# Expert ranks of one routing batch: eight small products replaced by two, over running sums made on VectorE

**Trace summary.** How to read it: one execution, slowest core, us unless ns; L and a number is a source line. 1 busy time by engine, 2 the same in 40 slices (tenths; PEclk the granted TensorE clock), 3 DMA queues, 4 the chain that set the end, 5 groups by cost and what they waited for, 6 DMA issues and landing times. The chain is left out here.

```text
span 3282.9 us, 98847 instructions
## 1 busy us (share of the span) xinstructions
PE 3102.7 (95%) x35236; PEld 2455.0 (75%) x35237; DVE 1982.7 (60%) x6084; ACT 1528.8 (47%) x4954; POOL 1054.7 (32%) x1515
## 2 busy tenths in 40 slices
PE   2999999999999999976999999979999999979999
PEld 2888888888888888865988989856666666646667
DVE  2666666666666666644444444438878888853332
ACT  1444444444444444432333333328777888742222
POOL 1223333333333333323000000037777888820000
PEclk9999999999999999987999999969999999979999
DMA  7000000000000000012111111100111000000000
GB/s 135 9 9 18 18 19 19 17 18 18 19 18 18 17 19 19 16 72 77 41 42 41 41 42 41 42 25 23 45 47 33 20 19 21 19 5 18 19 22 19
DMA packets 85956, 96.55 MB, mean 29 GB/s; under 512 B 22114, under 2 KB 77156, under 8 KB 85336
## 3 DMA queue, kind: packets, MB, share of 16 engines
q1 hardware_dynamic: 67240, 55.42, 6.2%
q0 software_dynamic: 18352, 36.22, 4.0%
HBM read 57.47 MB, written 33.82 MB: 28 GB/s over the span
## 5 line engine op out<-in xcount | busy, mean ns | idle before, releaser
L1235 ACT ACTIVATE hT<-bank,wb 128x128 f32<-128x128 f32 x816 | 225.8, 375 | 432.1 <-ACTq L1231 432.1
L1345 PE MATMUL bank<-shared,hT 128*128 x1632 | 301.5, 335 | 0.0
L1618 DVE TENSOR_REDUCE nm<-bank 128x3 f32<-128x384 f32 x512 | 260.1, 549 | 62.8 <-PE bank L1772 62.6
L106 POOL TENSOR_TENSOR ln_ve<-ln_mv,consts 128x1 f32<-128x1 f32 x192 | 36.5, 190 | 774.9 <-POOLq L105 774.9
L1437 POOL DMA_INDIRECT shared<-yslots,yrows x64 | 69.3, 1082 | 660.0 <-POOLq L1142 640.5
L1345 PEld LDWEIGHTS bank<-shared,hT 128*128 128x128 f32 x1632 | 261.5, 190 | 16.6 <-issue 0.2
L501 ACT ACTIVATE shared<-bank,nmax 128x128 f32<-128x128 f32 x768 | 269.4, 398 | 3.2 <-ACTq L498 2.5
L1492 ACT ACTIVATE ex<-bank 128x384 f32<-128x384 f32 x512 | 222.0, 485 | 85.0 <-PE bank L1784 83.5
L1784 PE MATMUL bank<-shared,kp 32*128 32x384 f32 x1024 | 238.0, 540 | 3.7 <-ACT ex L1492 3.3
L1328 PE MATMUL bank<-zT,wb 128*128 128x128 f32 x1632 | 212.1, 280 | 2.9
L1328 PEld LDWEIGHTS bank<-zT,wb 128*128 128x128 f32 x1632 | 195.1, 194 | 17.1 <-issue 17.1
(11 more groups left out here) (338 smaller groups left out, 7444.6 us busy)
## 6 DMA issues: line engine op xcount, KB each, us to landing
zt<-zslots SPq DMA_DIRECT2D x136, 96.0 KB, 1.9
yslots<-yt SPq DMA_DIRECT2D x136, 96.0 KB, 1.6
out<-ob SPq DMA_DIRECT2D x16, 366.0 KB
shared<-in_moe_w SPq DMA_DIRECT2D x1, 4608.0 KB, 15.0
moe_w<-in_a SPq DMA_DIRECT2D x5, 582.0 KB
shared<-in_a SPq DMA_DIRECT2D x5, 576.0 KB
moe_w<-in_moe_w SPq DMA_DIRECT2D x2, 1152.0 KB
zslots<-zrow,slot_ids POOLq DMA_INDIRECT x128, 2.4
```

The lines of the kernel that those rows point to most:

```text
L1235: last = act.activation(hT[p][:, P * m:P * m + P], ps[2 * p + i][:, P * k:P * k + P], ACT.Gelu_apprx_tanh, bias=wb[p][:, F + HF + m:F + HF ...
L1345: last = pe.matmul(ps[4 + p][:, 0:D], hT[p][:, P * m:P * m + P], w2[:, bass.ds(e * (MT * D) + m * D, D)], start=(m == 0), stop=(m == MT - 1))
L1618: v.tensor_reduce(out=nm[x % 2][:, at:at + 3], in_=ps[i][:, 0:N3].rearrange("p (n j) -> p n j", j=P), op=ALU.max, axis=AX, negate=True).th ...
```

**Timings so far.**

| what | before |
|---|---|
| median of 3 runs | 3286.33 us (3279.75 to 3288.53) |
| the profiled execution | 3285.27 us, span 3282.9 us |
| granted TensorE clock, mean | 0.975 of full speed |
| PE busy over the span | 3102.7 us (95%) |
| DVE busy over the span | 1982.7 us (60%) |
| ACT busy over the span | 1528.8 us (47%) |
| records of L1037 and L1039 on PE | 128 and 128, so 16 in each of the 16 rankings |
| first and last start of L1037 | 227.3 and 1475.9 us |

**Reference program.**

```python
h = _L0_tok_ref(x, itok, ...)                      # embeddings with a gate
h = h + _L0_attn_ref(_layernorm(h), ...)           # 12 heads, relative keys and values
h = h + _L0_ffn_ref(_layernorm(h), ...)            # 8 experts, 2 chosen per token
h = h + _L1_attn_ref(_layernorm(h), ...)
h = h + _L1_ffn_ref(_layernorm(h), ...)
# in _L0_ffn_ref:
logits = x @ gate_w + gate_b
probs = jax.nn.softmax(logits, axis=-1)
topv, topi = jax.lax.top_k(probs, K)               # K = 2
comb = jnp.sum(topv[..., None] * jax.nn.one_hot(topi, E), axis=2)
h = jax.nn.gelu(jnp.einsum('bnd,edf->bnef', x, w1) + b1)
y = jnp.einsum('bnef,efd->bned', h, w2) + b2
ffn_out = jnp.einsum('bne,bned->bnd', comb, y)
```

**Patch.** In the turn in front, `chosen` now also makes `seen`, the running sums of the masks over the four sequences (a copy and three adds, each on the one before). `ranks` is two products: the triangle times `both`, and ones times `seen`, shifted by one sequence, which also gives the total that moves the base. They write the free end of bank 3 (columns from 432 on, behind the query relations), and TensorE issues them after the transposes of the probabilities, right ahead of the products with the relation table. The semaphore of the query relations covers both, and VectorE runs `ranked` after it has waited for it, ahead of the masking of the query relations. TensorE waits for `rank_free` ahead of the value products instead of ahead of the key projection.

```diff
--- before.py
+++ after.py
@@ -242,6 +242,7 @@
             gmax, gsum, ginv = (sb(n, [P, BATCH]) for n in ("gmax", "gsum", "ginv"))
             prob, left, hit, oh1, oh2, both, wt1, wt2, at1, at2, rank = (sb(n, [P, BATCH * E]) for n in (
                 "prob", "left", "hit", "oh1", "oh2", "both", "wt1", "wt2", "at1", "at2", "rank"))
+            seen = sb("seen", [P, BATCH * E])
             back8 = sb("back8", [P, E])
             best = sb("best", [P, BATCH])
             top2, w2s, s2f = (sb(n, [P, 2 * BATCH]) for n in ("top2", "w2s", "s2f"))
@@ -322,6 +323,7 @@
                                                 start=start and g == 0, stop=(g == NGV + NGH), skip_group_check=True)
                 return last
 
+            RANKS = TRIO * QSTEP
             def active(rows):
                 return self.c("active", rows).unsqueeze(1).to_broadcast([rows.stop - rows.start, TRIO, P])
 
@@ -632,9 +634,11 @@
                         v.sem_inc(S["y_free"], -1)
                     norm_apply(v, self.ln, T, h0[:], y[:], S["y_ready"])
 
-                def qr_evac():
+                def qr_evac(ranks_too=False):
                     v.wait_ge(S["qr_ps"], 1)
                     v.sem_inc(S["qr_ps"], -1)
+                    if ranks_too:
+                        ranked()
                     for e in range(2):
                         for h in range(2):
                             last = v.tensor_tensor(sides(qr)[half(e), h], trio(3 + e, half(h))[:, :, 0:P], active(half(h)), ALU.mult)
@@ -718,7 +722,14 @@
 
                 def chosen():
                     one_hot(oh2)
-                    v.tensor_tensor(both[:], oh1[:], oh2[:], ALU.add).then_inc(S["chosen"], 1)
+                    own(v.tensor_tensor(both[:], oh1[:], oh2[:], ALU.add))
+                    v.tensor_copy(seen[:, 0:E], both[:, 0:E])
+                    own(v.tensor_tensor(seen[:, E:2 * E], both[:, 0:E], both[:, E:2 * E], ALU.add))
+                    for j in range(2, BATCH):
+                        last = v.tensor_tensor(seen[:, E * j:E * j + E], seen[:, E * j - E:E * j], both[:, E * j:E * j + E], ALU.add)
+                        if j + 1 < BATCH:
+                            own(last)
+                    last.then_inc(S["chosen"], 1)
 
                 def shares(b):
                     own(v.tensor_tensor(gsum[:], top2[:, 0:2 * BATCH:2], top2[:, 1:2 * BATCH:2], ALU.add))
@@ -735,11 +746,10 @@
 
                 def ranked():
 
-                    v.wait_ge(S["rank_ps"], 1)
-                    v.sem_inc(S["rank_ps"], -1)
-                    own(v.tensor_tensor(by_expert(rank), ps[6][:, 0:BATCH * E].rearrange("p (j e) -> p j e", e=E),
+                    n = BATCH * E
+                    own(v.tensor_tensor(by_expert(rank), ps[3][:, RANKS:RANKS + n].rearrange("p (j e) -> p j e", e=E),
                                         self.slotbase[:].unsqueeze(1).to_broadcast([P, BATCH, E]), ALU.add))
-                    own(v.tensor_tensor(self.slotbase[:], self.slotbase[:], ps[6][:, BATCH * E:BATCH * E + E], ALU.add))
+                    own(v.tensor_tensor(self.slotbase[:], self.slotbase[:], ps[3][:, RANKS + n:RANKS + n + E], ALU.add))
                     v.sem_inc(S["rank_free"], 1)
 
                 def place(b, q):
@@ -831,16 +841,19 @@
                     maxima()
                     if n > 0:
                         add_proj(b - 1)
-                        if j % BATCH == 3 and n >= BATCH:
-                            ranked()
                         norm_statistics(v, self.ln, T, h[:, bass.ds((b - 1) * D, D)])
                     normalise()
                     if n > 0:
                         tail_norm(b - 1, (j - 1) % RING, times if times is not None else (b - 1) // RING)
                     if n + 2 < B:
                         embed(b + 2)
+                    ranking = j % BATCH == 3 and n >= BATCH
                     if n + 1 < B:
-                        qr_evac()
+                        qr_evac(ranks_too=ranking)
+                    elif ranking:
+                        v.wait_ge(S["rank_ps"], 1)
+                        v.sem_inc(S["rank_ps"], -1)
+                        ranked()
                     av_evac()
                     if n + 2 < B:
                         gate()
@@ -931,10 +946,12 @@
                                                  start=False, stop=(k == TRIO - 1), skip_group_check=True)
                         last.then_inc(S["k_ps" if which else "qk_ps"], 1)
 
-                def query_relations():
+                def query_relations(ranking=False):
 
                     pe.wait_ge(S["q_in"], 1)
                     pe.sem_inc(S["q_in"], -1)
+                    if ranking:
+                        ranks()
                     last = relations(pe, relk, lambda e, h: sides(qa, QSTEP)[half(e), h], True)
                     last[1].then_inc(S["qr_ps"], 1)
 
@@ -1033,12 +1050,8 @@
                     pe.wait_ge(S["chosen"], 1)
                     pe.sem_inc(S["chosen"], -1)
                     n = BATCH * E
-                    for j in range(BATCH):
-                        pe.matmul(ps[6][:, n:n + E], self.c("ones"), both[:, E * j:E * j + E], start=(j == 0), stop=(j == BATCH - 1))
-                    for j in range(BATCH):
-                        last = pe.matmul(ps[6][:, E * j:n], self.c("ones" if j else "tri"), both[:, 0:n - E * j],
-                                         start=(j == 0), stop=(j == BATCH - 1), skip_group_check=True)
-                    last.then_inc(S["rank_ps"], 1)
+                    pe.matmul(ps[3][:, RANKS:RANKS + n], self.c("tri"), both[:], start=True, stop=False, skip_group_check=True)
+                    return pe.matmul(ps[3][:, RANKS + E:RANKS + E + n], self.c("ones"), seen[:], start=False, stop=True, skip_group_check=True)
 
                 vrow_T(0)
                 word_proj()
@@ -1057,29 +1070,25 @@
                 def step(b, j, n, _times=None):
                     pe.wait_ge(S["v_in"], 2)
                     pe.sem_inc(S["v_in"], -2)
+                    ranking = j % BATCH == 3 and n >= BATCH
                     scores()
                     if n + 1 < B:
                         y_T()
                     if n > 0:
                         out_proj()
-                    ranking = j % BATCH == 3 and n >= BATCH
-                    if ranking:
-                        ranks()
-
                     def banks_free():
                         if n > 0:
                             pe.wait_ge(S["proj_free"], 1)
                             pe.sem_inc(S["proj_free"], -1)
-                        if ranking:
-                            pe.wait_ge(S["rank_free"], 1)
-                            pe.sem_inc(S["rank_free"], -1)
                     if n + 1 < B:
                         qk_proj(before_k=banks_free)
                     else:
                         banks_free()
                     probs_T()
+                    if ranking and n + 1 == B:
+                        ranks().then_inc(S["rank_ps"], 1)
                     if n + 1 < B:
-                        query_relations()
+                        query_relations(ranking)
                     if n > 0:
                         z_T((j - 1) % RING)
                     if n + 2 < B:
@@ -1098,6 +1107,9 @@
                         v_proj()
                         pe.wait_ge(S["qr_in"], 1)
                         pe.sem_inc(S["qr_in"], -1)
+                    if ranking:
+                        pe.wait_ge(S["rank_free"], 1)
+                        pe.sem_inc(S["rank_free"], -1)
                     values()
                     value_relations()
                 turns(pe, step)
```

**After the run.** The kernel now needs 0.71% less time.

| what | before | after |
|---|---|---|
| median | 3280.99 us of 5 runs (3279.75 to 3288.53) | 3258.49 us of 5 runs (3256.41 to 3266.21) |
| ratio, 95% interval | | 0.9929 (0.9913 to 0.9945) |
| the profiled execution | 3285.27 us, span 3282.9 | 3257.34 us, span 3255.5 |
| granted TensorE clock, mean | 0.975 | 0.975 |

A forecast was written before the change was run, and what follows sets the result against it. The prediction took TensorE to bound the first stage: 1.28 us net saved in each of 15 ranking turns, 19.2 us in all, with VectorE's additions mostly hidden, giving 3268 us, range 3260 to 3280.

The forecast's parts named there:

- TensorE sets the turn: First stage: TensorE is busy nine tenths or more of almost every slice, while VectorE and ScalarE have room.
- passes off it are the gain: First stage: a matmul leaving TensorE shortens the turn if no other engine then comes last; about 0.107 us a pass.
- The size of the saving in a ranking turn: Rank products on TensorE: eight cost 1.71 us, two left cost 0.43, net 1.28 us a ranking turn.
- VectorE's additions find room: Running sums, about 1.0 us in the turn in front, and rank adds, about 0.7 us, mostly fit VectorE's waits.
- what sticks out: Running sums beyond the wait for the norm's root: an estimated 0.4 us, delaying the next turn's first maxima only slightly.
- the move: Two rank adds, about 0.7 us, go from before normalisation to before masking query relations; the 1.59 us there absorbs the delay.
- The ranking after the last turn: After the first stage nothing hides: about 1.0 us more on VectorE, 1.3 us less on TensorE, nearly even.

**Why the prediction was right in direction and too careful in size.**

**That TensorE sets the turn, and that passes off it are the gain: right, and the main cause of the result.** The prediction said that TensorE bounds the first stage, which goes through the 64 sequences one a turn, and that eight rank products cost more than two. They are computed in 15 of these turns, the ranking turns; the others are plain turns. A pass is one of the two loads of weights, each with its matmul, that a float32 product leaves in the trace. Two products in place of eight, with nothing moved, brought the kernel to 0.9931 of its time (0.9914 to 0.9947) and a ranking turn from 22.99 to 21.91 us; the whole change gave 0.9929 (0.9913 to 0.9945) and 21.57 us. All eight products moved to the new place gave 0.9993 (0.9982 to 1.0004) and 22.89 us. So 12 passes less in each ranking turn carry at least three quarters of its gain. At the new place a pass less was worth 0.110 us, and the weight loads of the eight products followed each other at 0.11 us whether the output had 8 columns or up to 32; the weights had 128 columns. The section on LDWEIGHTS of the page "TensorE: Matmul & The Clock Gate" of the Trainium skill gives a weight load as its columns over 1.2 in ns, which would be an estimated 0.107 us; the trace agrees at the high clock level.

**The size of the saving in a ranking turn, 1.28 us: 0.14 too small.** This is the first term of the sum that was mis-sized. The prediction took 1.71 us for the eight products, from the starts of the matmuls around them, and 0.43 for the two at the same price. Measured over whole turns, the eight cost 22.99 - 21.21 = 1.78 us and the two 21.57 - 21.21 = 0.36. The two are cheaper than four passes because at the new place they stand where TensorE idled, and so are the eight when moved there (22.89 - 21.21 = 1.68). In a plain turn the first weight load of the query relations waits 0.17 us behind the transposes, and in the ranking turn it starts without a gap behind the rank products. The changed kernel, a plain turn and then a ranking turn:

```profile
721.29 1.72 PEld L322 LDWEIGHTS bank<-qa,relk 64*64 64x64 f32 x88 [0.17 <-issue]
```

In the ranking turn the same load starts at 742.87 us with no idle time listed, 0.05 us after the rank products' last weight load ended at 742.82. What makes the gap in a plain turn was not isolated. The relations work on tiles of 64x64 and the transposes on the whole array; the section Key Properties of the page "TensorEngine Tiling (Array Packing)" of the Trainium skill says that a change of the tiling mode drains TensorE, which fits a gap that is shorter behind 32 columns than behind 128, and no run here tests it. Fifteen times 0.14 is 2.1 us.

**That VectorE's additions find room: right, and for one of them it was the place that gave the room.** The copy and three adds of the running sums took about 0.9 us. With them alone added, ranking and plain turns kept 22.99 and 21.21 us: most of the work fits in VectorE's wait for the root of the norm, and what sticks out delays the next `y` by 0.28 us, where the prediction let an estimated 0.4 stick out, and costs TensorE nothing. The two adds of the ranks now stand ahead of the masking of the query relations, which ends 1.27 us before the value products start. Left ahead of the normalisation of the probabilities, with two products on TensorE, they cost: TensorE waited at the transposes of the probabilities, and the ranking turn lost about 0.25 us. The prediction saw the move as harmless; it is also needed, once TensorE has become faster. With eight products it was worth 0.10 us a turn, with two 0.34.

**The ranking after the last turn, "nearly even": wrong, it saved 1.5 us.** The prediction set 1.0 us more on VectorE against 1.3 less on TensorE. From the masks to the first add of the ranks it took 4.04 us before and 2.53 after. Before and after, the end of the first stage:

```profile
1474.17 0.19 DVE L721 TENSOR_TENSOR both<-oh 128x32 f32<-128x32 f32 x1
1474.48 1.78 PEld L1037 LDWEIGHTS bank<-both,consts 128*128 128x128 f32 x8 [6.91 <-issue]
...
1476.14 1.83 PEld L1039 LDWEIGHTS bank<-both,consts 128*128 128x128 f32 x8
...
1478.21 0.19 DVE L740 TENSOR_TENSOR rank<-bank,slotbase 128x32 f32<-128x32 f32 x1 [3.85 <-DVEq L739]
```

```profile
1447.63 0.19 DVE L725 TENSOR_TENSOR both<-oh 128x32 f32<-128x32 f32 x1
...
1448.95 0.50 PEld L1053 LDWEIGHTS bank<-both,consts 128*128 128x128 f32 x2 [7.75 <-issue]
...
1449.33 0.55 PEld L1054 LDWEIGHTS bank<-seen,consts 128*128 128x128 f32 x2
...
1450.16 0.19 DVE L750 TENSOR_TENSOR rank<-bank,slotbase 128x32 f32<-128x32 f32 x1 [1.33 <-DVEq L880]
```

The granted clock there is 0.50 of full speed, the 1.2 GHz level; TensorE had been almost idle for about ten microseconds. This is the kernel before, in two stretches (busy time and count of each engine, granted clock, DMA share, GB/s):

```profile
1462.00:1474.00 12.00, 1.72 (x7) 1.17 (x6) 4.35 (x21) 0.79 (x3) 7.65 (x10) 0.63 0.90 354
1474.00:1479.00 5.00, 3.56 (x16) 3.49 (x16) 0.62 (x5) 0.00 (x0) 0.86 (x1) 0.50 0.72 251
```

The 16 passes take 3.7 us from the first product to the add, and the four take 1.2; the sums cost 1.0 us between the masks and the first product. The prediction priced these passes as at the high level.

**What the sum left out: 2.5 us outside the ranking products, 2.1 of them waits.** VectorE stops for 0.35 us at one place in every 128 of its records, about every 32 us; the stop shows at 20 of 39 such places of the kernel before. Before the change every second stop fell on nearly the same place of a turn, at the statistics and the normalisation, where TensorE follows with little slack. The turn then took 0.19 to 0.25 us more, in 13 of 54 turns; after the change in 2. The running sums added to the kernel before, with all products left in place, also brought 13 such turns down to 2 and took 2.6 us out of 63 turns, while eight products moved to the new place without the sums left 9. So it is mainly the changed length of VectorE's list that moves the stops, and not the place of the ranks. The stops go with packets of 8192 bytes in a DMA queue for instructions, which start within 1 us of 32 of the 39 places; that the loading of instructions stops VectorE is inferred and not shown. The other 0.4 us lie in the first two turns, and their cause stays open.

**The range, 3260 to 3280 us, missed by 1.5 us.** The sum was 19.2 us. The trace shows 15 x 1.42 = 21.3 us from the ranking turns, 2.5 from what the sum left out and 1.5 from the last ranking, about 25 us in all; by the medians it is 22.5, and the interval of the ratio allows 18 to 29, so the times of the whole kernel alone don't refute 19.2. The range also started from a median of 3286.33 us of three runs, where five gave 3280.99. 22.5 us off the first would be 3263.8 us, inside the range: the terms that were too small and the lower median together carried the result out of it.

**What to carry to other kernels.**

Small products on a full TensorE are paid by the pass and not by their columns: sum the masks first on an engine that waits anyway, and give TensorE fewer, wider products. Price such a group by the difference between a whole turn with it and one without it, and price the same group again by the clock of each stretch in which it runs. When TensorE gets shorter in a turn, ask which engine it now overtakes: with eight products the same two adds on VectorE cost nothing that shows ahead of the normalisation, and with two about 0.25 us a turn.

**What the runs showed of the hardware.**

- VectorE's stops of 0.35 us fell on every 128th of its records (its sequencer's counted), about every 32 us of the first stage, in all five kernels. They show at 20 of 39 such places in the kernel before, and at 32 of them a packet of 8192 bytes of the queue `q14 instruction` starts within 1 us. Where they fall moves with the length of VectorE's list, and that decides whether one costs TensorE about 0.2 us or nothing: 2.1 us of this kernel came and went with an edit that has nothing to do with them.
- A pass of a float32 product with 128 columns of weights and 8 to 32 columns of output took 0.11 us at the 2.4 GHz level, and 0.21 at the 1.2 GHz level (eight weight loads from 1474.48 to 1476.14 us, where the second group starts).
